# Two attention layers on eight cores: a third home for the turned blocks and a longer distance from scores to attention matmuls in the first layer

**Profiler page.** How to read it: one execution, slowest core, us unless ns; L and a number is a source line. 1 busy time by engine, 2 the same in 40 slices (tenths; PEclk the granted TensorE clock), 3 DMA queues, 4 the chain that set the end, 5 groups by cost and what they waited for, 6 DMA issues and landing times.

```text
span 436.9 us, 7326 instructions; the slowest of 8 cores (426.2 to 436.9 us)
## 1 busy us (share of the span) xinstructions
PE 400.8 (92%) x2638; PEld 355.9 (81%) x2638; DVE 335.1 (77%) x527; ACT 272.2 (62%) x454; POOL 247.8 (57%) x145
## 2 busy tenths in 40 slices
PE   6597799999999989998999999999998997999985
PEld 5267677997898889787878988898888986888985
DVE  0299878986998898697869988989876158487882
ACT  1466777687677767865867777678755325434641
POOL 0175797777868678666867785778746201011421
PEclk9696999999999999999999999999999998999999
DMA  6839757855975795587558756765565100024443
GB/s 142 285 83 258 184 127 215 223 121 123 250 180 116 203 231 128 112 212 207 111 125 244 198 114 146 159 158 128 122 189 116 30 2 0 2 51 101 107 109 115
DMA packets 52531, 62.55 MB, mean 143 GB/s; under 512 B 5584, under 2 KB 45648, under 8 KB 52048
## 3 DMA queue, kind: packets, MB, share of 16 engines
q1 hardware_dynamic: 51952, 61.04, 56.0%
q10 hardware_dynamic: 544, 1.05, 1.1%
HBM read 19.60 MB, written 1.05 MB: 47 GB/s over the span
## 4 chain that ended last, share of the span: by engine, by line
PE 46%; DMA 15%; DVE 14%; POOL 9%; ACT 7%; SPq 6%; issue 3%; ACTq 0%; DVEq 0%
PE a_ps L337 25%; DMA pt<-turned 12%; PE m_ps L337 12%; PE s_ps L337 8%; POOL pt_lo L1044 8%; DVE turned L812 6%; SPq L285 6%; ACT pt_hi L632 4%; DMA x_raw<-x_dram 3%; DVE pexp L800 2%; DVE pt_lo L822 2%; DVE neg_max L988 1%; ACT kt L632 1%; ACT pexp L742 1%; PE s_ps L466 1%
## 5 line engine op out<-in xcount | busy, mean ns | idle before, releaser
L1044 POOL TENSOR_TENSOR pt_lo<-pt,pt_hi 128x1024 fp32r<-128x1024 f32 (+2 forms) x72 | 165.5, 2298 | 136.3 <-ACT pt_hi L632 135.9
L337 PE MATMUL a_ps<-v,pt_hi 128*128 128x256 f32 x1088 | 202.6, 287 | 19.8 <-POOL pt_lo L1044 18.8
L337 PEld LDWEIGHTS a_ps<-v,pt_hi 128*128 128x128 f32 x1088 | 172.1, 193 | 30.3 <-POOL pt_lo L1044 25.8
L812 DVE STREAM_TRANSPOSE turned<-pexp 128x1024 f32<-128x1024 f32 x72 | 149.4, 2075 | 9.0 <-DMA pt<-turned 5.2
L337 PE MATMUL a_ps<-v,pt_lo 128*128 128x256 f32 x544 | 154.7, 284 | 0.0
L337 PEld LDWEIGHTS a_ps<-v,pt_lo 128*128 128x128 f32 x544 | 104.9, 193 | 0.0
L632 ACT ACTIVATE pt_hi<-pt 128x1024 fp32r<-128x1024 f32 (+2 forms) x80 | 76.6, 967 | 42.4 <-DMA pt<-turned 42.4
L671 ACT ACTIVATE pexp<-pexp,neg_max 128x1024 f32<-128x1024 f32 x64 | 73.5, 1149 | 36.9 <-DVE neg_max L805 36.8
L800 DVE CUSTOM_DVE_ANT_0 pexp<-s_ps,fixed 128x1024 f32<-128x1024 f32 x64 | 78.1, 1220 | 23.3 <-PE s_ps L337 23.3
L337 PE MATMUL s_ps<-kt,qs 128*128 128x512 f32 x256 | 77.0, 424 | 2.5 <-ACT kt L632 2.5
L337 PEld LDWEIGHTS s_ps<-kt,qs 128*128 128x128 f32 x256 | 46.0, 193 | 15.6 <-issue 6.7
(11 more groups left out here) (119 smaller groups left out, 342.0 us busy)
## 6 DMA issues: line engine op xcount, KB each, us to landing
pt<-turned SPq DMA_DIRECT2D x288, 128.0 KB, 2.7
tok<-x_tok_dram SPq DMA_DIRECT2D x15, 512.0 KB, 6.3
x_raw<-x_dram SPq DMA_DIRECT2D x14, 512.0 KB, 5.2
kt<-kt SPq DMA_DIRECT2D x7, 512.0 KB, 5.9
x_raw<-x_dram ACTq DMA_DIRECT2D x2, 512.0 KB, 10.1
tok<-qkv_w_dram SPq DMA_DIRECT2D x1, 768.0 KB, 6.5
out_dram<-u SPq DMA_DIRECT2D x3, 256.0 KB, 3.0
fixed<-consts_dram SPq DMA_DIRECT2D x1, 576.0 KB, 15.5
```

Of the source, the lines that this page charges most:

```text
L337: return nc.tensor.matmul(o, a, b, start=start, stop=stop)
L812: nc.vector.transpose(turned_32[:, n % 2, :, :, :].rearrange("p q a c -> p a q c"), pexp[:, n % 2, :].rearrange("p (a r q) -> p a q r", a= ...
L1044: nc.gpsimd.tensor_tensor(by_quadrants(pt_lo, n, part), by_chunks(n, part), by_quadrants(pt_hi, n, part).bitcast(F32), ALU.subtract)\
```

**Starting point.**

| what | value |
|---|---|
| three runs | 435.29, 435.88, 436.22 us |
| the profiled execution, its own time | 438.65 us |
| its span on the slowest core (core 5) | 436.9 us |
| spans of cores 0 to 7 | 432.1, 426.2, 435.3, 430.4, 436.0, 436.9, 435.1, 428.7 us |
| granted clock of cores 0 to 7, mean | 0.976, 0.988, 0.971, 0.976, 0.975, 0.977, 0.964, 0.980 |
| busy share on core 5 | PE 92%, DVE 77%, ACT 62%, POOL 57% |

**Computes.**

```python
# layer 0
v = einsum('oc,bcn->bno', Wv, x);  q, k = 64-wide projections of x
relation = softmax((q k) / dist, axis=-1)        # 1024 x 1024 per image
y = relation @ v
u = Wu y
u_hat = (u - mean) * rsqrt(var + eps)            # mean, var over ALL 8 images
x1 = relu(u_hat * gamma + beta + x)
# layer 1
h = group_norm(x1)
q, k, v = qkv_w h + qkv_b
x1 + proj_w (softmax(q k * C**-0.5) v) + proj_b
```

**Change tried.** Layer 0 gets three homes for `turned_32`, `pt`, `pt_hi` and `pt_lo` (layer 1 keeps two). The third home of `pt_hi` and `pt_lo` lies in the first halves of `in_hi` and `in_lo`. Each wait for a free home in layer 0 asks for block n - 3 where it asked for n - 2. `A_LAG` and `Z_LAG` go from 4 to 5: attention matmuls and both parts of z come one step later in the order of every engine, and the tables of the last steps move by one as well. The high part stays at three steps behind (`H_LAG`), and so does GpSimd's low part. The tables `GRAM`, `GRAM_ADDED`, `QK` and the loads stay.

```diff
+SLOTS = (3, 2)
...
-H_LAG, A_LAG, Z_LAG = 3, 4, 4
+H_LAG, A_LAG, Z_LAG = 3, 5, 5
...
-TURN_Z = {0: 64, 1: 64, 2: 65, 3: 66, 4: 67, 5: 67, 6: 68, 7: 68}
-Z_TAKEN_ACT = {0: 64, 2: 66, 4: 67, 6: 68, 7: 68}
-Z_TAKEN_DVE = {1: 65, 3: 67, 5: 68}
-GRAM_OWN = {0: 65, 1: 65, 2: 65, 3: 66, 4: 66, 5: 67, 6: 67, 7: 68}
+TURN_Z = {0: 65, 1: 65, 2: 66, 3: 67, 4: 68, 5: 68, 6: 69, 7: 69}
+Z_TAKEN_ACT = {0: 65, 2: 67, 4: 68, 6: 69, 7: 69}
+Z_TAKEN_DVE = {1: 66, 3: 68, 5: 69}
+GRAM_OWN = {0: 66, 1: 66, 2: 66, 3: 67, 4: 67, 5: 68, 6: 68, 7: 69}
...
-        turned_32 = sb("turned_32", [P, 2, QUADS, NT, QUAD])
-        pt = sb("pt", [P, 2, QUADS, NT, QUAD])
-        pt_hi = sb("pt_hi", [P, 2, NT, P], F32R)
-        pt_lo = sb("pt_lo", [P, 2, NT, P], F32R)
+        turned_32 = sb("turned_32", [P, 3, QUADS, NT, QUAD])
+        pt = sb("pt", [P, 3, QUADS, NT, QUAD])
+        pt_hi_own = sb("pt_hi", [P, 2, NT, P], F32R)
+        pt_lo_own = sb("pt_lo", [P, 2, NT, P], F32R)
...
+        pt_hi = (pt_hi_own[:, 0, :, :], pt_hi_own[:, 1, :, :],
+                 in_hi[:, 0, :].rearrange("p (a c) -> p a c", c=P))
+        pt_lo = (pt_lo_own[:, 0, :, :], pt_lo_own[:, 1, :, :],
+                 in_lo[:, 0, :].rearrange("p (a c) -> p a c", c=P))
+
+        def slot_of(layer, n):
+
+            return n % SLOTS[layer]
...
-                if n >= 2:
+                slot = slot_of(layer, n)
+                if n >= SLOTS[layer]:
 
                     if layer == 1:
-                        sp.wait_ge(pt_lo_dve, n - 1)
-                    sp.wait_ge(pt_lo_pool[layer], n - 1)
+                        sp.wait_ge(pt_lo_dve, n - SLOTS[layer] + 1)
+                    sp.wait_ge(pt_lo_pool[layer], n - SLOTS[layer] + 1)
...
             def take_hi(layer, n):
-                if n >= 2:
-                    act.wait_ge(values[layer], n - 1)
-                act.wait_ge(pt_moved[layer][n % 2], moves_before(n) + 16 * QUADS)
+                if n >= SLOTS[layer]:
+                    act.wait_ge(values[layer], n - SLOTS[layer] + 1)
+                act.wait_ge(pt_moved[layer][slot_of(layer, n)], moves_before(layer, n) + 16 * QUADS)
...
             def turn_blocks(layer, n):
                 dve.wait_ge(exps[layer], n + 1)
-                if n >= 2:
-                    dve.wait_ge(pt_moved[layer][n % 2], moves_before(n))
+                slot = slot_of(layer, n)
+                if n >= SLOTS[layer]:
+                    dve.wait_ge(pt_moved[layer][slot], moves_before(layer, n))
```

More of the change, by code:

```diff
@@ L209, in attention_blocks @@
         pt_lo_dve = sem("pt_lo_dve")
-        pt_moved = [[sem(f"pt_moved{block}_{slot}") for slot in range(2)] for block in range(2)]
+        pt_moved = [[sem(f"pt_moved{block}_{slot}") for slot in range(SLOTS[block])]
+                    for block in range(2)]
         scaled = sem("scaled")
@@ L241, in fold_bank, with by_chunks, by_quadrants, moves_before @@
             return a_ps[:, (1, 0, 1)[f], :].rearrange("p (k c) -> p k c", c=C)
[L243 to L252, removed]
+        pt_hi = (pt_hi_own[:, 0, :, :], pt_hi_own[:, 1, :, :],
[4 more added lines that the diff above has]
+            return n % SLOTS[layer]
+        def by_chunks(layer, n, chunks):
+            return pt[:, slot_of(layer, n), :, chunks, :].rearrange("p i a c -> p a i c")
+        def by_quadrants(split, layer, n, chunks):
+            return split[slot_of(layer, n)][:, chunks, :].rearrange("p a (i c) -> p a i c", c=QUAD)
+        def moves_before(layer, n):
+            return 16 * QUADS * (n // SLOTS[layer])
         block = ctx.enter_context(nc.Block())
@@ L278, in move_quadrants @@
                 sp.wait_ge(blocks_turned[layer], n + 1)
-                if n >= 2:
+                slot = slot_of(layer, n)
+                if n >= SLOTS[layer]:
                     if layer == 1:
-                        sp.wait_ge(pt_lo_dve, n - 1)
-                    sp.wait_ge(pt_lo_pool[layer], n - 1)
+                        sp.wait_ge(pt_lo_dve, n - SLOTS[layer] + 1)
+                    sp.wait_ge(pt_lo_pool[layer], n - SLOTS[layer] + 1)
                 for i in range(QUADS):
-                    sp.dma_start(pt[:, n % 2, i, :, :].rearrange("p a c -> p (a c)"),
-                                 turned_32[i * QUAD:(i + 1) * QUAD, n % 2, :, :, :]
-                                 .rearrange("r q a c -> r q (a c)")).then_inc(pt_moved[layer][n % 2], 16)
+                    sp.dma_start(pt[:, slot, i, :, :].rearrange("p a c -> p (a c)"),
+                                 turned_32[i * QUAD:(i + 1) * QUAD, slot, :, :, :]
+                                 .rearrange("r q a c -> r q (a c)")).then_inc(pt_moved[layer][slot], 16)
             def load_x(b, h):
@@ L397, in attend @@
                             pe.wait_ge(proj1_lo, V_GROUP[m // 2] + 1)
-                    last = mm3(value_bank(layer, n)[:, 0:C], pt_hi[:, n % 2, m, :], pt_lo[:, n % 2, m, :],
+                    last = mm3(value_bank(layer, n)[:, 0:C], pt_hi[slot_of(layer, n)][:, m, :],
+                               pt_lo[slot_of(layer, n)][:, m, :],
                                v[:, slot, m, 0:C], v[:, slot, m, C:2 * C], m == 0, m == NT - 1)
@@ L646, in take_hi @@
             def take_hi(layer, n):
-                if n >= 2:
-                    act.wait_ge(values[layer], n - 1)
-                act.wait_ge(pt_moved[layer][n % 2], moves_before(n) + 16 * QUADS)
+                if n >= SLOTS[layer]:
+                    act.wait_ge(values[layer], n - SLOTS[layer] + 1)
+                act.wait_ge(pt_moved[layer][slot_of(layer, n)], moves_before(layer, n) + 16 * QUADS)
                 for part in lo_parts(layer, n):
-                    copy(by_quadrants(pt_hi, n, part), by_chunks(n, part))\
+                    copy(by_quadrants(pt_hi, layer, n, part), by_chunks(layer, n, part))\
                         .then_inc(pt_hi_done[layer], 1)
@@ L809, in turn_blocks @@
                 dve.wait_ge(exps[layer], n + 1)
-                if n >= 2:
-                    dve.wait_ge(pt_moved[layer][n % 2], moves_before(n))
-                nc.vector.transpose(turned_32[:, n % 2, :, :, :].rearrange("p q a c -> p a q c"),
+                slot = slot_of(layer, n)
+                if n >= SLOTS[layer]:
+                    dve.wait_ge(pt_moved[layer][slot], moves_before(layer, n))
+                nc.vector.transpose(turned_32[:, slot, :, :, :].rearrange("p q a c -> p a q c"),
                                     pexp[:, n % 2, :].rearrange("p (a r q) -> p a q r", a=NT, q=QUADS))\
@@ L821, in take_lo @@
                 part = lo_parts(1, n)[0]
-                nc.vector.tensor_tensor(by_quadrants(pt_lo, n, part), by_chunks(n, part),
-                                        by_quadrants(pt_hi, n, part).bitcast(F32), ALU.subtract)\
+                nc.vector.tensor_tensor(by_quadrants(pt_lo, 1, n, part), by_chunks(1, n, part),
+                                        by_quadrants(pt_hi, 1, n, part).bitcast(F32), ALU.subtract)\
                     .then_inc(pt_lo_dve, 1)
@@ L1043, in take_lo @@
                 part = parts[-1]
-                nc.gpsimd.tensor_tensor(by_quadrants(pt_lo, n, part), by_chunks(n, part),
-                                        by_quadrants(pt_hi, n, part).bitcast(F32), ALU.subtract)\
+                nc.gpsimd.tensor_tensor(by_quadrants(pt_lo, layer, n, part),
+                                        by_chunks(layer, n, part),
+                                        by_quadrants(pt_hi, layer, n, part).bitcast(F32),
+                                        ALU.subtract)\
                     .then_inc(pt_lo_pool[layer], 1)
```

**Effect.** The kernel now needs 2.9% less time.

The change makes the kernel faster: 0.9709 of the time before, 95% interval 0.9661 to 0.9758 (medians 425.93 and 436.22 us; runs in which a whole die ran longer at a lower clock are left out of the ratio). A second comparison gave 0.9717 (0.9682 to 0.9752; 423.5 against 435.9 us). So 12.3 to 12.7 us go. The forecast was 18.9 less, to 417.0: right in direction and in what frees TensorE, but half again too large. Both medians (423.5 and 425.9) lie above the 413.5 to 421 that it had from its own terms, and inside the wider 412.5 to 426.5. By the number alone the first rival, that only the repeated stalls go (426.1), would do as well. The trace decides against it: no attention block waits for GpSimd after 45 us on any of the eight cores, and none after 56 us in the second execution.

A forecast was written before the change was run, and what follows sets the result against it. TensorE was taken to bound layer 0, losing 25.8 us on core 5 to GpSimd's low part. Slowest core 6 at 418.0, 18.9 under 436.9, took the median 435.88 to 417.0 us; own terms 413.5 to 421, wider range 412.5 to 426.5.

The forecast's parts named there:

- the first rival: Layer 0: only the six repeated 1.46 us stalls go, those from slow landings could stay; 426.1 us, chance 13%.
- the 15 later stalls: TensorE's waits for GpSimd's low part after 60 us in layer 0; all should go, 17.6 us on core 5.
- the stall once per image: Six TensorE stalls of 1.43 to 1.46 us, from ScalarE copying k and q before the next high part; 8.7 us.
- The loop over two homes: Low part, move, high part, low part: 8.2 us per two blocks, 4.1 against TensorE's 4.71; one slow landing breaks it.
- The data is ready as before: Layer 0 attention: data timing unchanged while TensorE asks 4.71 us later, at least 3.80, so 17.6 us go.
- The cost of a stall: Counted by TensorE's weight loads as the whole cost: 1.46 us for the stall at 154.49.
- What is late next: Scores waiting for VectorE's scaling: some 33.5 us per image within 37.7; a 2.8 us lag stays hidden.
- The start: Before 60 us: 1.1 us gained by scores of block 5 in the first wait; 1.0 us of stalls left on core 6.
- The clock at the start: Rival: scores of block 5 break the idle time, so TensorE's upper clock stays; 2.2 us more, 414.8, chance 7%.
- The terms of core 6: Waits of 20.8 us, 3.8 at the first stall, 1.0 left, 1.1 gained: 435.1 - 17.1 = 418.0, the slowest core.
- The rivals that end slower: Layer 0 slowed by steady late landings (440 us, 3%) or by TensorE's lower clock (445 us at 13 blocks, 4%).
- the other loop: High part, exponential, transpose, move over three blocks: 6.7 us plus landing; decides from steady landings of 7.4 us, chance 3%.

The follow-up runs named there:

- lag_only: Changed kernel with two homes everywhere in layer 0, attention matmuls and z still five steps behind; 0.9871 of the time before.
- homes_only: Changed kernel with attention matmuls and z back at four steps behind, three homes kept; 1.000 of the time before.
- loads_cut: Kernel before, with tokens of images 2 to 7 and x of images 3 to 7 loaded only in part; 435.34 us in one execution.
- gram_fill10: Changed kernel with each image's first Gram pair one step later and 10 unread matmuls ahead of the first attention block; 0.9617 of the time before.
- x_gram_fill: Changed kernel with first Gram pairs one step later, x of image 2 loaded at steps 5 and 6, 36 unread matmuls in the first wait; 0.9655.

**Why the prediction was right, and where its size was off.**

By its own steps:

- *TensorE sets the pace and the 15 later stalls go.* Right: 278.8 of 280 us, and not one attention block waits for GpSimd after 45 us. `lag_only` shows that the distance does away with the stall once per image.
- *The loop over two homes breaks at a slow landing.* Wrong in the main. `homes_only` freed it and left 2.5 of 4.1 us of irregular stalls. The moves were late by themselves, beside the loads (`loads_cut`), and the 4.7 us of distance cover that.
- *"The data is ready as before", so the distance alone brings the 17.6 us.* Wrong without the third home: the distance alone brought 4.4 of 12.9 us. With two homes high part and moves come later when the attention matmuls do. What the third home does is to let the rest keep its place. The prediction saw it as relief for the moves, not as what the distance needs.
- *The cost of a stall.* Too large by about a ninth. I took the idle time of the weight loads, 1.46 us, for the whole. Start to start it is less. Kernel before, core 5, PE timeline:

```profile
152.38 1.09 PE L337 MATMUL s_ps<-kt,qs 128*128 128x512 f32 x4
...
154.50 0.50 PE L337 MATMUL a_ps<-v,pt_hi 128*128 128x256 f32 x2 [1.02 <-POOL pt_lo L1044]
...
157.46 1.12 PE L337 MATMUL m_ps<-z 128*128 128x260 f32 x8
```

  From scores to attention 2.12 us instead of 0.93, and attention 2.96 instead of 2.87: 1.28 to 1.30 us. Over 15 stalls of core 6 that is 2.4 us too much.
- *What is late next.* Missed. I checked the scores against VectorE's scaling and found slack, and said of the Gram tiles that they see the same order. Their first pair also waits for VectorE's low part of q, which the removed stall had hidden: 2.2 us. (VectorE's work per image adds up to 33.0 us by the prediction's own terms, not 33.5; nothing hangs on it.)
- *The start.* Mis-sized: I left 1.0 us of stalls on core 6; it has 0.4, 2.7 and 1.6, 4.7 in all, the last of them ahead of scores 8, which need k of image 1. 3.7 too little. Before, it had 2.3 us of them, behind a first attention block that took 2.3 us longer.
- *The clock at the start*, a rival with 7%: it came true on six of eight cores, in part by luck: in the eight kernels with distance five and nothing put into the wait (the changed one counted twice) it did so on 35 of 64 cores, in the three with distance four on 1 of 24. The first attention block took 4.3 to 5.3 us on all eight before and 2.97 to 2.99 on six after; two stayed at 4.5. My reading of core 1 was wrong on the way: its first pair took 0.50 us, but the whole block 4.47: the granted clock of core 1 was 0.96 from 30 to 31 us and 0.50 from 31 to 34. So its clock fell a little later, and no core kept the upper level before. (On core 0 of the changed kernel it was 1.00 from 33 to 36 us.) On core 6 that gives 2.3 back. As a gain in time it is worth little or nothing, since the stalls that follow grow by about as much.

The terms of core 6 close: 17.1 - 2.4 - 2.2 - 3.7 + 2.3 = 11.1 us, and its stretch went from 311.6 to 300.0, 11.6 us less. Of the 18.9 us 1.8 never were a gain of core 6: they are what core 5 was behind it in the one execution that I took as the base. That execution was a slow pick: its cores had a mean span of 432.6 us, those of 16 later runs 430.4, and its time of 438.65 us was set against the median of others. Between the two profiled executions the time fell by 17.0 us (438.65 to 421.67), between the medians of many runs by 12.3. That the first comes near the forecast is luck.

The rivals that end slower didn't come. The granted clock in the long stretch is 1.00 on all eight cores with TensorE busy in 277.8 to 278.8 of 280 us. The rule of the Trainium skill ("TensorE: Matmul & The Clock Gate", "Seeing it yourself"), a die at 13/16 of its clock under dense matmuls of three cores, isn't seen in this profiled execution. That steady landings of 7.4 us would be needed for the other loop stays argued: the median was 2.7 and the longest 7.2 (core 2, at the start).

**What to carry to other kernels.**

A long wait in a queue (102.6 us here) says little until it is known who is late because of it: removing it alone gave nothing that the ratio shows, and it mattered only once the distance had changed. When stages are pulled further apart, count the homes of each buffer that the moved stage frees; here distance without homes gave a third, homes without distance nothing clear of noise, both the whole. And behind each stall that goes, list every semaphore that the engine's next instructions wait for, since the one that was hidden in the same step is the next.

**What the runs showed that I had not expected.**

- The scores of one more block in the first wait (idle 2.4 us instead of 3.1 on core 0) went with the upper clock through the first attention block on six of eight cores, 2.97 us for 24 matmuls against 4.4; with the wait filled up (`gram_fill10`, `x_gram_fill`) it was all eight, twice.
- TensorE's start of the attention blocks can slip by 5.7 us at a cost of 1.1 us.
- The removal of the stall once per image (1.3 us, six times) laid bare another wait in the same steps, of 0.35 us each, that no row of the trace before names.
